# Last expert stage: routing weight multiplied into the up product, spread weights copied from their banks by ScalarE

## The diff under test

ScalarE copies the spread weights of a pair from their bank into SBUF (`copy_share`), after the rounding of the item before in its list. VectorE multiplies the up product by this copy, both ready without the silu, and then the result by the silu; `s_gated` now marks the second product, on which the rounding waits. The number of VectorE products stays two for each pair; ScalarE has one operation more. The weight banks come free with the copy. The weights of the second half are written one turn earlier in VectorE's list.

```diff
+    share = [room(W) for i in range(CRING)]
@@ tensor, spread(i)
-                pe.wait_ge(s_weighted, c - CRING + 1)
+                pe.wait_ge(s_share, c - CRING + 1)
@@ scalar
+        def copy_share(i):
+            c = weighted(i) - 1
+            act.wait_ge(s_c, c + 1)
+            if c >= CRING:
+
+                act.wait_ge(s_weighted, c - CRING + 1)
+            nc.scalar.activation(share[c % CRING][:, :], cbank[c % CRING][:, 0:W], ACT.Copy).then_inc(s_share, 1)
+
         def high(i):
-            act.wait_ge(*((s_weighted, weighted(i)) if place(i)[1] else (s_gated, i + 1)))
+            act.wait_ge(s_gated, i + 1)
@@ scalar, lead()
             high(0)
+            copy_share(1)
             high(1)
@@ scalar, rest()
                 if i > 1:
                     high(i)
+                if i + 1 < ITEMS and place(i + 1)[1]:
+                    copy_share(i + 1)
                 if i == TURNED_AT:
                     act.wait_ge(s_turned, 1)
@@ vector
         def gate(i):
 
+            x, up = gated[i % WIDE][:, :], gubank[i % RING][:, W:2 * W]
+            if i >= WIDE:
+
+                dve.wait_ge(s_lo, i - WIDE + 1)
+            if place(i)[1]:
+                c = weighted(i) - 1
+                dve.wait_ge(s_gu, i + 1)
+                dve.wait_ge(s_share, c + 1)
+                tt(x, up, share[c % CRING][:, :], ALU.mult).then_inc(s_weighted, 1)
+                dve.wait_ge(s_weighted, c + 1)
+                up = x
             dve.wait_ge(s_silu, i + 1)
-            if i >= WIDE:
-
-                dve.wait_ge(s_lo, i - WIDE + 1)
-            tt(gated[i % WIDE][:, :], gubank[i % RING][:, W:2 * W], silu[i % RING][:, :], ALU.mult).then_inc(s_gated, 1)
-
-        def weight(i):
-            c = weighted(i) - 1
-            dve.wait_ge(s_c, c + 1)
-            dve.wait_ge(s_gated, i + 1)
-            x = gated[i % WIDE][:, :]
-            tt(x, cbank[c % CRING][:, 0:W], x, ALU.mult).then_inc(s_weighted, 1)
+            tt(x, up, silu[i % RING][:, :], ALU.mult).then_inc(s_gated, 1)
@@ vector, lead() and rest(): next_item(i), which was weight(i) and gate(i + 1), becomes
+            for i in range(4):
+                gate(i)
...
             for i in range(3, ITEMS):
-                next_item(i)
+                if i + 1 < ITEMS:
+                    gate(i + 1)
...
-                if i == WEIGHTS_AT + 1:
+                if i == WEIGHTS_AT:
                     weights_out()
```

More of the change, by code:

```diff
@@ L1583, in second_experts @@
     s_gated = sem("gated_ready")
-    s_weighted = sem("weighted_ready")
+    s_share = sem("spread_weights_copied")
+    s_weighted = sem("up_products_weighted")
     s_hi = sem("hid_hi_ready")
@@ L1755, in gate @@
         def gate(i):
-            dve.wait_ge(s_silu, i + 1)
+            x, up = gated[i % WIDE][:, :], gubank[i % RING][:, W:2 * W]
             if i >= WIDE:
                 dve.wait_ge(s_lo, i - WIDE + 1)
-            tt(gated[i % WIDE][:, :], gubank[i % RING][:, W:2 * W], silu[i % RING][:, :], ALU.mult).then_inc(s_gated, 1)
-        def weight(i):
-            c = weighted(i) - 1
-            dve.wait_ge(s_c, c + 1)
-            dve.wait_ge(s_gated, i + 1)
-            x = gated[i % WIDE][:, :]
-            tt(x, cbank[c % CRING][:, 0:W], x, ALU.mult).then_inc(s_weighted, 1)
+            if place(i)[1]:
[5 more added lines that the diff above has]
+                up = x
+            dve.wait_ge(s_silu, i + 1)
+            tt(x, up, silu[i % RING][:, :], ALU.mult).then_inc(s_gated, 1)
         def low(i):
```

## What the kernel has to compute

```python
shared = silu(xf @ Sg) * (xf @ Su) @ Sd
probs = softmax(xf @ Wr, axis=-1)
topk_p, topk_i = top_k(probs, 2)
cw = zeros((T, 16)).at[arange(T)[:, None], topk_i].add(topk_p)
def step(acc, ew):
    wg, wu, wd, c = ew
    y = silu(xf @ wg) * (xf @ wu) @ wd
    return (acc + y * c[:, None], None)
routed, _ = scan(step, zeros_like(xf), (Wg, Wu, Wd, cw.T))
return (routed + shared)
```

## Baseline

| | us |
|---|---|
| time, median of 3 runs | 607.54 (607.26 to 609.8) |
| the profiled execution's own time | 607.14 |
| its span (slowest of 8 cores; the others from 602.6) | 605.0 |
| busy: PE / DVE / ACT / POOL | 585.5 / 454.9 / 457.4 / 307.6 |

### One profiled run, no edit

The page is one execution under the profiler, slowest core; times in us unless marked ns, Lnnn a source line. Parts: engine busy times, 40 slices in busy tenths (PEclk is TensorE's granted clock), DMA queues, the critical chain, the costliest instruction groups (busy, mean ns, idle before and its releaser), DMA issues.

```text
span 605.0 us, 15657 instructions; the slowest of 8 cores (602.6 to 605.0 us)
## 1 busy us (share of the span) xinstructions
PE 585.5 (97%) x5649; PEld 367.4 (61%) x5649; DVE 454.9 (75%) x1113; ACT 457.4 (76%) x1323; POOL 307.6 (51%) x466
## 2 busy tenths in 40 slices
PE   8999989999999999889999999999999999999996
PEld 6543233453333356457777777778777777777985
DVE  4989989988888867786667666675777776777476
ACT  4999989999999977466776767765757666767744
POOL 2522256434551100157666577886576776764343
PEclk9999989999999999999999999999999999999999
DMA  6058421010000000000000100100000000000000
GB/s 187 30 134 223 121 56 29 1 31 1 1 2 2 2 2 1 1 2 2 1 2 2 41 2 2 36 3 1 3 1 7 19 19 8 1 1 3 1 2 18
DMA packets 19572, 15.09 MB, mean 25 GB/s; under 512 B 8052, under 2 KB 17015, under 8 KB 19368
## 3 DMA queue, kind: packets, MB, share of 16 engines
q1 hardware_dynamic: 19496, 14.09, 9.1%
HBM read 10.67 MB, written 0.26 MB: 18 GB/s over the span
## 4 chain that ended last, share of the span: by engine, by line
PE 53%; DVE 3%; issue 1%; POOL 1%; ACT 0%; POOLq 0%; DVEq 0%; ACTq 0%
PE a_bank L2096 16%; PE a_bank L2081 15%; PE a_score L2134 12%; PE a_bank L2067 5%; DVE a_e L2426 2%; PE a_bank L2074 1%; PE a_score L1631 1%; PE a_bank L2061 1%; PE a_bank L2048 1%; PE a_score L2048 1%; POOL v L1606 1%; PE a_score L1677 0%; DVE v L2391 0%; ACT v L1728 0%; DVE v L1761 0%
## 5 line engine op out<-in xcount | busy, mean ns | idle before, releaser
L972 ACT ACTIVATE a_e<-a_score,a_neg_max 128x256 f32<-128x256 f32 (+1 forms) x416 | 190.1, 506 | 8.5 <-DVE a_neg_max L1080 7.0
L2426 DVE TENSOR_SCALAR_CACHE_REDUCE a_e<-a_score,mask_fill 128x577 f32<-128x577 f32 (+1 forms) x128 | 133.7, 1046 | 59.9 <-PE a_score L2134 59.7
L1080 DVE TENSOR_REDUCE a_neg_max<-a_score 128x2 f32<-128x512 f32 (+1 forms) x208 | 132.6, 679 | 18.0 <-PE a_score L807 17.3
L2354 POOL TENSOR_SCALAR a_e<-a_e,a_recip 128x1601 f32<-128x1601 f32 x64 | 102.0, 1604 | 78.6 <-DVE a_recip L2438 78.6
L2217 ACT ACTIVATE a_e<-a_e,a_least 128x1601 f32<-128x1601 f32 x64 | 103.4, 1620 | 2.3 <-DVE a_least L2433 2.3
L2081 PE MATMUL a_bank<-ident,a_e 128*128 128x128 f32 (+1 forms) x832 | 99.6, 275 | 1.5 <-DVE cwT L2398 0.8
L2210 ACT ACTIVATE a_eT<-a_bank 128x512 f32<-128x512 f32 (+1 forms) x160 | 77.5, 537 | 29.4 <-PE a_bank L2081 29.4
L972 ACT ACTIVATION_READ_ACCUMULATOR a_e<-a_score,a_neg_max 128x1 f32 (+1 forms) x416 | 99.2, 238 | 0.0
L2096 PEld LDWEIGHTS a_bank<-a_eT,v 128*64 128x64 f32 (+1 forms) x1664 | 90.2, 137 | 13.0 <-issue 12.7
L2096 PE MATMUL a_bank<-a_eT,v 128*64 128x128 f32 (+1 forms) x1664 | 98.0, 275 | 0.0
L2081 PEld LDWEIGHTS a_bank<-ident,a_e 128*128 128x128 f32 (+1 forms) x832 | 90.6, 141 | 7.3 <-DVE v L2391 1.3
(11 more groups left out here) (292 smaller groups left out, 690.0 us busy)
## 6 DMA issues: line engine op xcount, KB each, us to landing
a_k_op<-a_k_parts SPq DMA_DIRECT2D x28, 100.1 KB, 2.2
v<-in_mask_BxSxS_ik SPq DMA_DIRECT2D x3, 512.0 KB, 7.5
v<-in_mask_BxSxS_ik SPq DMA_DIRECT2D x1, 1089.0 KB, 12.3
v<-in_ctx SPq DMA_DIRECT2D x2, 512.0 KB
a_wkv_in<-in_L_xattn_Wkv SPq DMA_DIRECT2D x1, 1024.0 KB, 14.6
v<-in_mask_BxSxS_ik SPq DMA_DIRECT2D x1, 577.0 KB, 10.2
v<-in_ctx SPq DMA_DIRECT2D x2, 256.0 KB, 4.4
a_wq_in<-in_L_xattn_Wq SPq DMA_DIRECT2D x1, 512.0 KB
```

Source lines behind the costliest of these rows:

```text
L972: ex = nc.scalar.activation(e[n % SLOTS][0:r, i, :], score[w % SCORES][0:r, i % 2, :], ACT.Exp, bias=neg_max[n % SLOTS][0:r, i:i + 1], acc ...
L1080: nc.vector.tensor_reduce(neg_max[n % SLOTS][0:r, w % 2 * 2:w % 2 * 2 + 2], score[w % SCORES][0:r, :, :], AX.X, ALU.max, negate=True).then ...
L2354: nc.gpsimd.tensor_scalar(x, x, recip[u % SLOTS][:, 0:1], 1.0, ALU.mult, ALU.mult).then_inc(s_norm, 1)
L2426: nc.vector.tensor_scalar(e[u % SLOTS][:, w], taken(i, half), sh.mask_fill[:, b * QT + q:b * QT + q + 1], None, ALU.add, ALU.min, accum_ou ...
```

## Forecast, written ahead of the run

Before the change TensorE sets the stage's pace; the change adds a ScalarE-VectorE loop. Seven turns 3.4 us, first-half turns about 2.5, side steps and waiting 2 to 3: about 8.2 us, so 615.7 us, between 611.0 and 619.5.

## Measured

Slower: a run takes 2.4% more time than it did.

| | us |
|---|---|
| time before, median of 4 runs | 608.62 (607.26 to 609.8) |
| time after, median of 4 runs | 622.99 (622.22 to 624.47) |
| ratio | 1.0244 (95% interval 1.0230 to 1.0259) |
| the profiled execution's own time after | 622.22 |
| its span after (slowest of 8 cores) | 620.4 |

The change makes the kernel 2.4% slower, 14.4 us by the medians. The sign was as forecast; the time lies above the range. Three of the runs further down each had one execution in the chip's slower state (one die at a lower granted clock, 647 to 708 us), and the times given for them are the medians of their other three.

A forecast was written before the change was run, and what follows sets the result against it.

The forecast's parts named there:

- The sign: Whole kernel: slower at chance 0.90, within 0.5% at 0.06, faster at 0.04.
- the product was off the path: Product moved ahead of the silu: not on TensorE's pacing path, so shortening an item's chain by 0.42 us buys little.
- the loop between ScalarE and VectorE: Copy, two products and rounding in turn: 1.62 us a turn, 0.48 us more than 1.14.
- taken to cancel against the overlap of consecutive ScalarE operations: Handoffs within a loop turn: assumed to cancel against ScalarE's overlap, leaving the turn at 1.62 us.
- Seven turns: Items 10 to 17: seven loop turns at 0.48 us extra each, 3.4 us.
- the first half: First half: about 2.5 us for six or seven loop turns, plus an estimated 2 to 3 us for side steps and waiting.
- VectorE's side steps in the loop: First half: additions for residual, normalising and routing stand in the loop; 2 to 3 us together with ScalarE's wait.
- ScalarE's wait for the turned rows: First half: ScalarE waits for these rows before its next rounding and copy; shares the estimated 2 to 3 us.

## Afterwards

### Why the prediction was right in its sign and wrong in its size

The forecast was 615.7 us, 8.2 us over before; the change cost 14.4 us (622.99 against 608.62, ratio 1.0244).

**The main cause.** The stage runs in items (the shared expert or a pair of routed experts), and between them VectorE's list holds side steps for the second half of the tokens: normalising, copying the normalised rows, routing. Before the change, such a step stood behind the silu product of item i+1; now VectorE finishes both products of item i+1, weights and all, before it. So the side steps, and the release of the bank with gate and up, wait for weights that TensorE spreads one item later. With only VectorE's side steps moved one item earlier, and every operation and the copy kept, the kernel took 615.49 us, ratio 1.0124: half of the loss (1.20 of 2.44%) was gone, and the three stretches from the output projection to the first routing step fell from 16.68 to 8.66 us (7.38 before), so 8.0 of the 9.3 us lost there came back. This includes the clock, which stayed at 1.00 there. With the copy alone, the products and side steps in their old order, the same stretches took 8.69 us.

**Borne out: the product was off the path.** The prediction said that the shortened chain of an item buys little, since the rounding of item 14 started 1.11 us after its product. Of the five stretches only one is shorter, from the first routing step to the turned weights, by 0.28 us, and no run ties that to the shorter chain.

**Right in kind, short in size: the loop between ScalarE and VectorE.** The copy for item i+1 waits for the rounding of item i, both products wait for the copy, and the next rounding waits for the products. Such a turn was put at 1.62 us, with the delays from the end of one operation to the start of the next (handoffs) taken to cancel against the overlap of consecutive ScalarE operations. The trace has 1.73: from the start of the copy 0.49 to the first product, 0.46 to the second, 0.46 to the rounding, 0.32 to the next copy. The handoffs came to 0.2 us and the overlap to 0.1, so they did not cancel. Seven turns cost 4.2 us more than before, not 3.4. With the copy placed before the rounding, which opens this loop, the kernel took 619.26 us, 3.7 us less. The sign was no luck: with the side steps moved and this loop kept, its turns still at 1.74 us, the kernel was 1.24% slower than before.

**Wrong: the first half.** It was put at 4.5 to 5.5 us: 2.5 for turns, and an estimated 2 to 3 for VectorE's side steps in the loop and ScalarE's wait for the turned rows, with no path through the lists worked out for it. It cost 10.6 us (projection to the end of item 10's last product, 13.75 before and 24.31 after). This is the step that failed. A side step in this list cost not its own length but the round that it waits for: the copied rows took a wait of 3.33 us and the first routing step 3.17 us, where VectorE had no wait before. Of the forecast's words only the clause that ScalarE waits for the turned rows before its next copy pointed there; that the turned rows in turn stand ahead of the spreading in TensorE's list was not followed.

**Not reckoned with: the clock.** Behind TensorE's longer waits its granted clock fell to 0.50 from about 587 to 596 us. With 33 additional TensorE products put into those waits, their results overwritten, the clock stayed at 1.00 there and the two stretches from the normalising to the first routing step were 2.1 us shorter on the profiled core; 0.6 us of it was lost again when the clock fell later, and the time, 621.18 us, is not clearly apart from that of the change.

**What is left.** With VectorE's side steps one item earlier and ScalarE's copy ahead of the rounding, the kernel took 613.01 us, still 0.87% over before. Seven items at 1.47 instead of 1.14 us are 2.3 us of it: the bank with gate and up is freed only after the weights are in, and the product of two SBUF tensors, 0.78 us, runs beside GpSimd. The rest, partly a lower clock behind the routing (0.70 from 593 to 598 us on the profiled core), was not taken apart.

### What to carry to other kernels

When two operations of a staggered list are merged or swapped, write down for every step behind them which item's data it now waits for, and follow that item's producer through the other engines' lists. A step that moves behind the next item's data can cost a whole round (here waits of 3.33 and 3.17 us) and not only its own duration. An early release (here a bank freed by the silu product alone) is lost when one more input stands ahead of it.

### What the runs showed of the hardware

A VectorE product of two SBUF tensors (128x256, fp32) took 0.42 to 0.43 us alone and mostly 0.72 to 0.78 us, at most 0.80, beside GpSimd's subtraction of 0.67 us; with one input in PSUM it took 0.41 to 0.42 us beside the same subtraction. The Trainium skill, "SBUF — State Buffer", section "Who interferes with whom", names this pair: a VectorE instruction with two SBUF inputs contends with a GpSimd instruction that reads SBUF. The traces agree.

The Trainium skill, "PSUM — Partial Sum Buffer", section "Specifications (TRN2)", says that a VectorE instruction may take at most one tensor input from PSUM; by that, up times weights needs one of them copied first. No run here shows it.
